# Swapping the side job and the transposes inside each half of an attention unit

**Profiler page.** The page is one execution under the profiler, slowest core; times in us unless marked ns, Lnnn a source line. Parts: engine busy times, 40 slices in busy tenths (PEclk is TensorE's granted clock), DMA queues, the critical chain, the costliest instruction groups (busy, mean ns, idle before and its releaser), DMA issues.

```text
span 1321.2 us, 30429 instructions
## 1 busy us (share of the span) xinstructions
PE 1203.1 (91%) x11410; PEld 946.4 (72%) x11410; DVE 999.6 (76%) x1855; ACT 1014.8 (77%) x2007; POOL 976.9 (74%) x649
## 2 busy tenths in 40 slices
PE   6599899989989989888999999999999999999798
PEld 4488787878767767756777777777777777777543
DVE  2388787877878868767788888888888888888433
ACT  3387777776778878878888989889889889899231
POOL 2387777766878878888788888888888888888122
PEclk9799999989989999988999999999999999999899
DMA  5759869494595875937161717171626253430300
GB/s 187 216 172 245 252 173 249 148 271 134 180 262 159 227 230 174 269 126 178 34 161 49 184 33 177 48 160 60 145 61 145 73 141 93 102 84 30 100 1 33
DMA packets 133347, 190.51 MB, mean 144 GB/s; under 512 B 14544, under 2 KB 74960, under 8 KB 132816
## 3 DMA queue, kind: packets, MB, share of 16 engines
q1 hardware_dynamic: 133200, 188.55, 52.3%
HBM read 133.83 MB, written 54.66 MB: 143 GB/s over the span
## 4 chain that ended last, share of the span: by engine, by line
PE 23%; DVE 10%; issue 8%; ACT 7%; DMA 3%; SPq 2%; POOL 0%; ACTq 0%; POOLq 0%; DVEq 0%
DVE nmax L788 5%; PE psum L469 5%; PE psum L425 4%; PE psum L519 4%; PE psum L573 3%; PE psum L438 3%; ACT mixT L629 3%; DMA k_st<-qk_parts 3%; ACT e L621 2%; PE psum L494 2%; SPq L1167 2%; PE psum L583 1%; DVE f_half_gate L869 1%; DVE psum L872 1%; ACT f_th L676 1%
## 5 line engine op out<-in xcount | busy, mean ns | idle before, releaser
L788 DVE TENSOR_REDUCE nmax<-psum 128x1 f32<-128x1024 f32 x512 | 623.7, 1218 | 140.5 <-PE psum L425 138.3
L621 ACT ACTIVATE e<-psum,nmax 128x1024 f32<-128x1024 f32 x512 | 573.9, 1121 | 196.6 <-DVE nmax L788 192.4
L1058 POOL TENSOR_TENSOR e<-e 128x1024 f32<-128x1024 f32 x254 | 604.1, 2378 | 21.2
L1055 POOL TENSOR_SCALAR e<-e,coef 128x1024 f32<-128x1024 f32 x254 | 285.3, 1123 | 220.9 <-DVE coef L799 220.0
L425 PE MATMUL psum<-k_st,q_st 96*128 96x512 f32 x1024 | 368.4, 441 | 63.5 <-DMA k_st<-qk_parts 31.6
L438 PE MATMUL psum<-ident,e 128*128 128x128 f32 x2048 | 314.8, 276 | 0.6 <-ACT mixT L629 0.6
L438 PEld LDWEIGHTS psum<-ident,e 128*128 128x128 f32 x2048 | 250.2, 142 | 84.5 <-issue 23.5
L629 ACT ACTIVATE mixT<-psum 128x512 f32<-128x512 f32 x512 | 307.0, 600 | 4.8 <-PE psum L438 4.8
L425 PEld LDWEIGHTS psum<-k_st,q_st 96*128 96x128 f32 x1024 | 168.2, 192 | 118.4 <-ACT e L621 39.2
L469 PE MATMUL psum<-mixT,v_st 128*32 128x128 f32 x4096 | 125.3, 274 | 3.6 <-DMA v_st<-v_rows 1.2
L469 PEld LDWEIGHTS psum<-mixT,v_st 128*32 128x32 f32 x4096 | 108.1, 110 | 16.4 <-issue 8.3
(11 more groups left out here) (105 smaller groups left out, 1251.9 us busy)
## 6 DMA issues: line engine op xcount, KB each, us to landing
k_st<-qk_parts SPq DMA_DIRECT2D x180, 256.0 KB, 6.5
q_st<-qk_parts SPq DMA_DIRECT2D x180, 128.0 KB, 4.9
q_raw<-in_wff SPq DMA_DIRECT2D x48, 352.0 KB, 3.9
qk_parts<-p_out_lo SPq DMA_DIRECT2D x64, 256.0 KB, 3.2
qk_parts<-p_out_hi SPq DMA_DIRECT2D x64, 256.0 KB, 3.6
p_w_raw<-in_w SPq DMA_DIRECT2D x40, 256.0 KB, 4.1
v_st<-v_rows SPq DMA_DIRECT2D x16, 512.0 KB, 4.0
w_ternary<-q_tern SPq DMA_DIRECT2D x24, 176.0 KB, 4.4
```

What stands on the lines that cost most here:

```text
L621: nc.scalar.activation(e[:, n % E_RING, a, :], score_bank[a].rearrange("p b k -> p (b k)"), ACT.Exp, bias=nmax[:, a, n % 2:n % 2 + 1], acc ...
L788: nc.vector.tensor_reduce(nmax[:, a, n % 2:n % 2 + 1], score_bank[a], axis=AX.XY, op=ALU.max, negate=True).then_inc(maxed[a], 1)
L1055: nc.gpsimd.tensor_scalar(e[:, n % E_RING, 1, :], e[:, n % E_RING, 1, :], coef[:, n % SUMS:n % SUMS + 1], 1.0, ALU.mult, ALU.mult).then_in ...
L1058: nc.gpsimd.tensor_tensor(e[:, n % E_RING, 0, :], e[:, n % E_RING, 0, :], e[:, n % E_RING, 1, :], ALU.add).then_inc(blended_pool, 1)
```

**Starting point.**

- median of 3 runs: 1320.73 us (1320.25 to 1321.1)
- profiled execution: 1322.97 us, span 1321.2 us
- busy: TensorE: 1203.1 us, 91%
- busy: ScalarE: 1014.8 us, 77%
- busy: VectorE: 999.6 us, 76%
- busy: GpSimd: 976.9 us, 74%
- mean granted TensorE clock: 0.972

**Task.**

```python
q1, k1, q2, k2, v = (heads(x @ w.T) for w in (q1_w, k1_w, q2_w, k2_w, v_w))
attn1 = softmax(einsum('bhqd,bhkd->bhqk', q1, k1) / scale)
attn2 = softmax(einsum('bhqd,bhkd->bhqk', q2, k2) / scale)
out = einsum('bhqk,bhkd->bhqd', attn1 - lam * attn2, v)
x = layernorm(x + merge(out) @ o_w.T)
g = silu(x @ w1q.T) * (x @ w3q.T)      # w1q, w3q, w2q: ternary weights
x = layernorm(x + g @ w2q.T)
```

**Change tried.** In each half of a unit TensorE's order of the transposes and the side job's part is swapped. In the first half ScalarE's order of the copy of the transposes and the taking of the side job's result is swapped too. Nothing is added or removed.

```diff
@@ tensor_program
             for a in range(2):
                 if u < UNITS:
                     scores(pe, u, a)
+                side_job(pe, u - 1 + a, 1 - a)
                 if 0 <= u - LAG < UNITS:
                     flip(pe, u - LAG, a)
-                side_job(pe, u - 1 + a, 1 - a)
@@ scalar_program
             for a in range(2):
                 if u < UNITS:
                     exponentials(act, u, a)
+                if a == 0:
+                    scalar_take(act, u - 1)
                 if 0 <= u - LAG < UNITS:
                     evacuate(act, u - LAG, a)
-                if a == 0:
-                    scalar_take(act, u - 1)
```

**Estimate beforehand.** The prediction took a loop through two engines, ScalarE and VectorE, 4.14 us a hidden unit, to set the pace. Its terms, 14 + 5 - 3 = 16 us less, gave 1305 us, 8 in 10 between 1289 and 1321 us.

**Outcome.** The kernel needs nearly the same time, 0.39% more.

The changed kernel takes 1325.73 us (median of 20 runs, 1320.07 to 1330.95) against 1320.8 us (median of 20 runs, 1312.57 to 1325.98): a ratio of 1.0039, 95% interval 1.0025 to 1.0052. It is a little slower.

The account below looks back on a forecast made before the run.

Parts of the forecast that it names:

- The shortened loop: Hidden units: taking ScalarE's 0.47 us copy out of the loop returns half the gate's 26.1 us idle, 14 us.
- the next limit: Hidden units: ScalarE, idling only 0.22 us in the unit shown, limits next, so about half the gate's idle returns.
- The other gains: Smaller similar waits behind other side jobs, the values' normalisation and the projections' split: a few microseconds, 5 us in the sum.
- the charge of 3 us for TensorE's bank waits: Second half: bank waits, 10.7 us in 35 units, lengthen by up to about 0.5 us each; 3 us charged.
- the earlier gate: VectorE's gate, coming sooner, was to answer part of TensorE's lengthened bank waits; 3 us stayed charged.
- The rival that the prediction named: Hidden and projection units: about 60 lose 0.5 us of TensorE, 14 us returns, about 1337 us; slower had chance 0.16.

**Why the prediction was wrong.**

**The outcome.** 1305 us was forecast, with 1289 to 1321 us as the range; the kernel takes 1325.73 us, 4.9 us more than before. The main cause is TensorE's order in the second half of each unit. There the side job waits for its PSUM bank, which VectorE empties only after the unit's first maximum. Before the change the transposes ran ahead of the job and filled that wait. Now TensorE waits first, and the transposes come between the side job and the next unit's scores, which start 0.39 to 0.41 us later for it. With the transposes put first again in the second half alone, and all else of the change kept, the kernel takes 1307.36 us: this one part costs 18.4 us (16.5 us by the ratios to the kernel before). With two of its four transposes in front, half of that comes back (1315.65 us).

**The shortened loop: right.** The prediction took ScalarE's copy out of the loop of exponentials, tanh, gate and maximum, and estimated 0.2 us a hidden unit. Units with pieces of the hidden layer in both halves went from 4.14 to 3.89 us, 0.25 us over 48 of them, and the gate's wait of 26.1 us for the tanh vanished. ScalarE became the next limit, as forecast: it has no idle time in such a unit. ScalarE's swap alone gave 1315.81 us.

**The other gains: mis-sized.** The sum had 14 + 5 = 19 us of gain. With the transposes first in the second half, 13.6 us were measured (11.4 us by the ratio). Part of what the hidden units win is given back where the second half starts a long job: even in that kernel units with a values job took 4.47 us in place of 4.26 us and those with an output projection 4.34 us in place of 4.02 us, 23 x 0.21 + 10 x 0.32 = 8.0 us for which the sum had no term. In the values units VectorE's low half of the gated result, which frees the bank, now comes right behind ScalarE's high half, 0.08 us after the exponentials where it came 0.12 us ahead of them. The 5 us forecast from smaller waits behind the other side jobs are not separated by any run. TensorE's swap in the first half brought the median from 1315.81 to 1307.36 us, but by the ratios only about 4 us, within the noise.

**The step that failed: the charge of 3 us for TensorE's bank waits.** The mechanism was named, that the transposes fill time that TensorE would have waited anyway, but the term was sized from one row, 10.7 us in 35 waits, which is the waits of hidden jobs for a bank that another hidden job held before. The waits of hidden and projection jobs for the bank of a values job (13.7 and 14.0 us) and those of values jobs for the bank of a hidden one (8.0 us) were left out; all together were 46.4 us before and are 100.6 us after. Even on that row the prediction's own 0.5 us for each wait made 35 x 0.5 = 17.5 us; it went down to 3 us because the earlier gate was to answer part of it. The earlier gate did not: what frees the bank is the low half of the gated result, which still comes after the unit's first maximum on VectorE and is now held up by ScalarE's high half as well (4.9 us in 24 waits, none before). In a hidden unit the side job starts 0.65 us after the exponentials, where it was 0.35 us. What the runs showed in place of 3 us is 18.4 us. Of the 21 us by which the sum missed, 15 us are this term and 5 us the gains.

**Where the loss shows is not where it arises.** Units that start a values job in the second half went from 4.26 to 4.86 us, and those with an output projection from 4.02 to 4.51 us. Putting the transposes first in just these units gave only 4 us back (1321.76 us). In the traces the scores behind a full hidden job then still start 0.39 us late; the hidden unit is no longer for it, but the values unit behind it takes 4.78 us in place of 4.48 us, with its bank already free. So the wait has to be covered in the short jobs' halves as well. The rival that the prediction named, about 60 bank waits that lose 0.5 us each and 1337 us in the end, had the right cause and direction; its gain of 14 us is near the measured 13.6 us, its loss of 30 us too large against 18.4 us.

**What stays open.** The loss that remains when the transposes are first only ahead of the long jobs was followed through the trace for the values units alone, not for the output projections' units (4.55 us) and the stage of projections before unit 112. The split of the 18.4 us between stages is uncertain: 13.1 us in the feed-forward stage and 5.2 us in the projections by medians whose runs spread by about 8 us, 8.8 and 7.7 us by the ratios.

TensorE did not let the transposes pass the waiting job: in a unit with a values job of the changed kernel they began at 808.25, after the job, although its weight load had waited 0.92 us; with the transposes put first they ran ahead of that job (0.60 us from 806.81). The Trainium skill, TensorE: Matmul & The Clock Gate, section "Step-by-step: what each phase is for", says that only weight loads are pulled ahead and that the matmuls themselves stay in program order. The trace agrees as far as these transposes go.

**What to carry to other kernels.**

Here independent work in front of a wait was nearly free up to the length of the wait, and behind it it delayed what came next: four transposes of 0.61 us moved the next scores by 0.39 to 0.41 us. Before moving such work, list every row in which that engine waits at that place, for all kinds of job, and charge up to the length moved for each; take a discount only for something a row shows. When a reorder has several sites, price each of them alone; here one site gained and another lost more. Where a trace shows the loss in long units, look also at the short units ahead of them, for as long as the engine has no idle time in which to catch up.

**What was not expected.**

The changed kernel's 20 runs spread from 1320.07 to 1330.95 us, those of before from 1312.57 to 1325.98 us. The two profiled spans, 1318.3 and 1321.2 us, therefore pointed the other way than the medians, 1325.73 and 1320.8 us: for a change below half a per cent, one trace gives the waits and the time of each kind of unit, but not the verdict. The mean granted clock of TensorE goes with this spread: a straight line fitted within each kernel's runs, 120 in all, gives about 0.7 us less for each 0.001 of clock (an estimate). It does not explain the differences between kernels. The changed kernel's runs average 0.9696, those of the kernel before that list a clock 0.9710, and those with only the first half's side job first 0.9706, which makes about 1 us of the 4.9 us and less of the 18.4 us.
